# An attention and expert layer in hand-ordered slots: turns behind the third score unit, position columns and expert comparison behind the normalising, tanh table loaded at a slot's start

## The chip, the cores and the metric

One Trainium2 chip, eight cores, one launch. Each core works alone on 2 of the 16 batch rows (512 tokens of 128 channels). The metric is the device time of the slowest core in microseconds. In all texts "core" is one of the eight, and a time in a trace counts from the first instruction of that core.

## What is computed

```python
x = x + layernorm(attention(layernorm(x)))
x = x + layernorm(experts(layernorm(x)))
# attention: 16 heads of 64
q, k = rmsnorm(x @ Wq) * q_rms_w, rmsnorm(x @ Wk) * k_rms_w
gate = softplus(einsum('bthd,hd->bht', k, u / |u|) / 8)
bias = -max(i - j, 0) * softplus(omega)[h] * slope[h] * gate[b, h, i]
attn = softmax(q @ k.T / 8 + bias, causal);  y = (attn @ v) @ Wproj
# experts: 16 routed (4 kept, of 2 groups out of 4, by comparison of scores) and one shared pair
h = silu(x @ gate_w.T) * (x @ up_w.T);  out = sum of combine[t, e] * h @ down_w.T, plus the shared ones
```

## The kernel before

**Slots.** After a prologue each core makes two passes t = 0, 1, one for each batch row's attention, in eight slots m = 0 to 7, one for each pair of heads; a tail ends the second row. "Slot (t, m)" is that place. All five engines run the same lists (`FIRST_SLOTS`, `SECOND_SLOTS`, lines 27 to 47) in order, each its own part of a piece. So the order of the work is written out by hand, and an engine never overtakes a piece in its own queue. A slot holds, for TensorE: the scores of pair m in three units (`scores`, L958 and L966; the third unit has the two smallest key blocks), probabilities times V of the pair before (`pv`, L989), and other pieces between them:

- `tq`, `tk`: the turns (transposes) of q and k of the next pair (L939). ScalarE rounds q and k to a high part (`high_q` L710, `high_k` L715); VectorE makes the low part (`low_q` L1391, `low_k` L1398). The next slot's scores need all four.
- `ty`: the turn of finished outputs (L997), of the pair before last in the first pass; ScalarE copies it to `yT` (L738).
- `qk0`, `qk1`, `v0`, `v1`: projections, four tiles of 512 columns per group of eight heads and kind, three matmuls each (L932 to L934). ScalarE squares (L762) and copies (L752) q and k; VectorE sums the squares (L1405) and, where a group ends, ScalarE takes roots (L674, L676) and VectorE corrects them (L1356 to L1359). V is evicted by VectorE in pass 0 (L1628) and by ScalarE otherwise (L787).
- `al`: the turn of the position columns (L1028), which VectorE makes in `alibi_columns` (11 instructions, L1459 to L1476) from the gates that ScalarE makes in `softplus` (L727 to L731). Scores of heads 0 to 7 and 8 to 15 need one such turn each.
- `xT`, `xnT`, `gl`, `proj`, `route`, `gate`, `up`, `wT`, `wbc`: turns of the normalised rows, gate logits, output projection, routing scores, the experts' two products, the turn of the routing weights and their broadcasts, for the other batch row.

**Banks.** The pieces share four PSUM banks in the order of the lists (`bank`, `free_bank`): a piece waits until the piece four before it has been taken out, which is told in the table `consumed`. For `tq` that is the low part of q, for `tk` the low part of k, for `pv` the normalising (L1380, L1385), for `gate` VectorE's first product (L1583), for `up` its second (L1587). Score units use two pairs of banks in turn: a unit waits for the exponentials (`exps`, L700) of the unit two before it.

**Order within a slot.** TensorE: first and second unit, `pv` of two heads, the pieces "ahead of the third unit", the third unit, the rest. `TURNS_AHEAD` says how many of the turns go ahead, by slot: most times the turns of q and k and of y. ScalarE: exponentials of the units, in the same order (turns of y go behind the third unit's), then in slot 2 of each pass `softplus`, then the rest. POOL: causal masks (L587) on the exponentials, and reciprocal roots of the layer norms. VectorE: normalising of two heads, then the pieces in the list's order; behind `tk` comes the scaling of the q and k of a later pair (`scale_pair`, L1418).

**What stands at slot ends before.** VectorE makes `alibi_columns` at the end of slots (0, 2) and (0, 6) and compares the experts (`route_compare`, `route_experts`, L1535 to L1559) at the end of (1, 5); `route_weights` stands behind the normalising of (1, 6). ScalarE rounds the selector (`sel_rounded`, L668, 96 x 1024) at the end of (0, 3). The table that holds tanh is loaded where the first tanh is, in (1, 4) (L745). All loads from memory are issued by SyncE and ScalarE at the start; the change touches none.

## Time and profile before

| | |
|---|---|
| median of 3 runs | 253.86 us (253.08 to 277.93) |
| the profiled execution's own time | 254.71 us |
| its span on the slowest core (7) | 253.0 us; the eight cores 250.4 to 253.0 |
| TensorE busy | 228.7 us, 90% of the span |
| VectorE, ScalarE, POOL busy | 70%, 56%, 23% |
| chain of work that ended last | TensorE 69%, VectorE 17%, ScalarE 5% |

The profile is of core 7, the slowest. The span is from its first to its last instruction; 1.7 us of the execution lie around it. Matmuls are pipelined, so a busy TensorE is not one at its peak, but an idle one is idle. An instruction's row gives its own duration; ScalarE and VectorE start the next one up to 0.15 us before a row of one ends, so what a queue costs is the distance of two starts.

### The profile page before, as it was taken

What the parts mean: (1) busy time and instruction counts of PE and PEld (TensorE: products, weight loads), DVE (VectorE), ACT (ScalarE), POOL (GpSimd) and SP (SyncE); (2) the same over time, 40 slices, a digit from 0 to 9 for tenths busy, and PEclk for the clock granted to TensorE, in tenths of its full rate; (3) what the DMA queues carried; (4) which work ended last, traced back from release to release, by engine and by line L of the source; (5) the groups of instructions that cost most, each with busy time, mean ns of one, the idle gap of its engine ahead of it and who ended that gap; (6) DMA issues with size and microseconds to landing.
All of it is one profiled execution on the core that took longest, in us unless ns stands there. A gap on an engine that the chain in (4) does not pass through costs nothing.

```text
span 253.0 us, 6675 instructions; the slowest of 8 cores (250.4 to 253.0 us)
## 1 busy us (share of the span) xinstructions
PE 228.7 (90%) x2675; PEld 188.9 (75%) x2675; DVE 176.8 (70%) x494; ACT 142.5 (56%) x309; POOL 58.4 (23%) x114
## 2 busy tenths in 40 slices
PE   0497999996999999799999999899989999999892
PEld 0385677975788787677898788678767888998691
DVE  2669698777667758758726895688985468577943
ACT  3398888682668878349736756935454221425120
POOL 1550763210121320203021322303020213100142
PEclk9999999996799999799999999999999999999997
DMA  4698001000000000000000000000000000000011
GB/s 119 226 300 235 3 0 44 3 3 0 1 3 3 4 1 3 0 3 3 3 0 3 1 3 3 1 3 3 0 3 3 1 3 0 3 0 0 4 41 41
DMA packets 5550, 6.76 MB, mean 27 GB/s; under 512 B 1200, under 2 KB 3632, under 8 KB 5520
## 3 DMA queue, kind: packets, MB, share of 16 engines
q1 hardware_dynamic: 5168, 6.06, 8.3%
q8 instruction: 21, 0.34, 0.6%
q10 hardware_dynamic: 352, 0.28, 0.3%
q14 instruction: 9, 0.07, 0.1%
HBM read 5.82 MB, written 0.52 MB: 25 GB/s over the span
## 4 chain that ended last, share of the span: by engine, by line
PE 69%; DVE 17%; ACT 5%; issue 4%; POOL 2%; DMA 1%; POOLq 0%; DVEq 0%; ACTq 0%
PE ps_scores L958 13%; PE ps_work L989 13%; PE ps_work L932 6%; PE ps_work L933 5%; PE ps_work L934 5%; PE ps_work L939 5%; PE ps_scores L966 3%; PE ps_work L1130 3%; PE ps_work L997 3%; PE ps_work L1070 3%; PE ps_work L1195 2%; PE ps_scores L1139 2%; DMA xin<-in_x 1%; ACT sq L762 1%; DVE th L1583 1%
## 5 line engine op out<-in xcount | busy, mean ns | idle before, releaser
L700 ACT ACTIVATE probs<-ps_scores 128x384 f32<-128x384 f32 (+1 forms) x96 | 43.6, 533 | 27.3 <-PE ps_scores L966 27.2
L587 POOL TENSOR_SCALAR_AFFINE_SELECT probs<-probs 128x384 f32<-128x384 f32 x64 | 30.3, 506 | 115.2 <-ACT probs L700 115.2
L989 PE MATMUL ps_work<-v,probs 128*64 128x66 f32 x1280 | 40.9, 223 | 0.0
L989 PEld LDWEIGHTS ps_work<-v,probs 128*64 128x64 f32 x1280 | 38.7, 138 | 2.8 <-issue 2.7
L958 PE MATMUL ps_scores<-q_lo,k_hi 64*128 64x256 f32 (+2 forms) x128 | 29.1, 449 | 0.1
L1405 DVE TENSOR_REDUCE ssq<-sq 128x8 f32<-128x512 f32 x32 | 21.4, 681 | 9.8 <-ACT sq L762 9.3
L1418 DVE TENSOR_TENSOR qk<-qk,rms 128x512 f32<-128x512 f32 x32 | 23.7, 778 | 0.1
L932 PE MATMUL ps_work<-w_lo,xT_hi 128*128 128x512 f32 x48 | 22.7, 472 | 1.0 <-ACT xT_hi L793 1.0
L958 PE MATMUL ps_scores<-q_hi,k_hi 64*128 64x256 f32 (+2 forms) x128 | 21.3, 327 | 0.0
L958 PE MATMUL ps_scores<-q_hi,k_lo 64*128 64x256 f32 (+2 forms) x128 | 21.2, 327 | 0.0
L762 ACT ACTIVATE sq<-ps_work 128x512 f32<-128x512 f32 x32 | 19.6, 613 | 2.8 <-PE ps_work L934 1.3
L966 PE MATMUL ps_scores<-alibi_queries,alibi_keys 64*128 64x512 bf16 (+3 forms) x128 | 20.5, 314 | 0.0
L933 PE MATMUL ps_work<-w_hi,xT_lo 128*128 128x512 f32 x48 | 20.3, 423 | 0.0
L934 PE MATMUL ps_work<-w_hi,xT_hi 128*128 128x512 f32 x48 | 20.1, 419 | 0.0
L752 ACT ACTIVATE qk<-ps_work 128x512 f32<-128x512 f32 x32 | 19.8, 618 | 0.0
L958 PEld LDWEIGHTS ps_scores<-q_lo,k_hi 64*128 64x128 f32 x128 | 12.9, 197 | 8.5 <-issue 8.0
L939 PE MATMUL ps_work<-consts,qk 128*128 128x128 f32 x128 | 17.6, 279 | 1.6 <-DVE qk L1418 1.6
L710 ACT ACTIVATE q_hi<-ps_work,wqk 128x512 fp32r<-128x512 f32 x16 | 11.0, 690 | 12.7 <-PE ps_work L939 12.7
L1391 DVE SCALAR_TENSOR_TENSOR q_lo<-ps_work,wqk,q_hi 128x512 fp32r<-128x512 f32 x16 | 12.0, 747 | 6.8 <-ACT q_hi L710 6.8
L939 PEld LDWEIGHTS ps_work<-consts,qk 128*128 128x128 f32 x128 | 13.8, 141 | 3.2 <-issue 2.2
L1385 DVE TENSOR_TENSOR y_pair<-ps_work,rsum 128x256 f32<-128x256 f32 x32 | 13.6, 425 | 2.1
L997 PE MATMUL ps_work<-consts,y_pair 128*128 128x128 f32 x60 | 10.1, 298 | 4.5 <-DVE y_pair L1385 4.5
(212 smaller groups left out, 462.8 us busy)
## 6 DMA issues: line engine op xcount, KB each, us to landing
hT<-in_gate_up_T SPq DMA_DIRECT2D x3, 256.0 KB, 7.3
dn<-in_down_T SPq DMA_DIRECT2D x1, 576.0 KB, 9.6
xin<-in_x SPq DMA_DIRECT2D x2, 256.0 KB, 3.7
hT<-in_Wk SPq DMA_DIRECT2D x2, 256.0 KB, 5.9
hT<-in_Wq SPq DMA_DIRECT2D x2, 256.0 KB, 7.5
probs<-in_WkT SPq DMA_DIRECT2D x1, 512.0 KB, 7.3
hT<-in_Wv SPq DMA_DIRECT2D x2, 256.0 KB, 7.6
wp<-in_Wproj SPq DMA_DIRECT2D x1, 512.0 KB, 9.9
```

Of the source, the lines that this page charges most:

```text
L587: last = pool.affine_select(out=v, in_=v, compare_op=ALU.is_ge, fill=0.0, base=0, pattern=[[0, len(cols)], [1, P]], channel_multiplier=-1)
L700: act.activation(pr[2 * (m % 2) + b][:, c0:c0 + n], ps_s[(3 * m + k) % 2][b][:, skipped:skipped + n], ACT.Exp).then_inc(exp_ready, 1)
L762: act.activation(sq[i % 2][:, :], bank(t, kind, i)[:, :], ACT.Square).then_inc(sq_ready, 1)
L932: pe.matmul(dst, lhs_hi, rhs_lo, start=True, stop=False)
L933: pe.matmul(dst, lhs_lo, rhs_hi, start=False, stop=False)
L934: return pe.matmul(dst, lhs_hi, rhs_hi, start=False, stop=True)
L939: last = pe.transpose(dst[:, n * P:(n + 1) * P], tok[:, n, 2 * m:2 * m + 2, :].rearrange("p h d -> p (h d)"), ident[:, :])
L958: pe.matmul(ps_s[n_unit % 2][b][:, c:c + n], lhs[half_of(b), keys], rhs[half_of(b), queries], start=lhs is kh and rhs is ql, stop=False)
L966: last.append(pe.matmul(ps_s[n_unit % 2][b][:, c + n - WIDTH[j]:c + n], alT[m // 4][half_of(b), keys], alQ[half_of(b), m % 4, T - WIDTH[j] ...
L989: last = pe.matmul(y[rows_, i * P:i * P + VW], pr[h % 4][:, at:at + P // 2], vg[g][:, j, c:c + VW], start=(j == 0), stop=(j == i))
L1405: dve.tensor_reduce(ssq[:, 1 - is_k(i), tile_of(i), :], sq[i % 2][:, :].rearrange("p (h d) -> p h d", d=D), AX_X, ALU.add).then_inc(ssq_re ...
L1418: dve.tensor_tensor(tokens, tokens, rms[:, g, :, 1 - is_q, in_group].unsqueeze(3).to_broadcast([P, NT, 2, D]), ALU.mult).then_inc(q_scaled ...
```

## The change

Turns go behind the third score unit, apart from those of the normalised rows (`xT`, `xnT`) and slot (0, 0). ScalarE follows the same order: also `softplus` of slot 2 now stands ahead of the rounding of q and k. In pass 0 the columns are made inside the slot after, behind the scaling, and their turn becomes the slot's last piece. The comparison of experts goes from the end of (1, 5) behind the low part of k in (1, 6), the weights behind that slot's pieces, their turn and the ninth gate and up into (1, 7). ScalarE evicts three of the four tiles of `v1` in pass 0, with waits that keep the count of `v_ready` in order. The selector is rounded at the start of (0, 7) and the table with exp and tanh is loaded at the start of (1, 4).

```diff
--- before.py
+++ after.py
@@ -28,11 +28,11 @@
     [("tq", 1), ("tk", 1), ("qk1", 0), ("qk1", 1), ("qk1", 2)],
     [("tq", 2), ("tk", 2), ("qk1", 3), ("qk1", 4), ("qk1", 5)],
     [("tq", 3), ("tk", 3), ("ty", 0), ("qk1", 6), ("qk1", 7), ("v1", 0)],
-    [("tq", 4), ("tk", 4), ("ty", 1), ("v1", 1), ("al", 1), ("v1", 2), ("v1", 3)],
+    [("tq", 4), ("tk", 4), ("ty", 1), ("v1", 1), ("v1", 2), ("v1", 3), ("al", 1)],
     [("xT", 0), ("tq", 5), ("tk", 5), ("ty", 2), ("qk0", 0), ("qk0", 1), ("qk0", 2)],
     [("tq", 6), ("tk", 6), ("ty", 3), ("qk0", 3), ("qk0", 4), ("qk0", 5)],
     [("tq", 7), ("tk", 7), ("ty", 4), ("gl", 0), ("qk0", 6), ("qk0", 7), ("v0", 0)],
-    [("tq", 0), ("tk", 0), ("ty", 5), ("ty", 6), ("v0", 1), ("al", 0), ("v0", 2), ("v0", 3)],
+    [("tq", 0), ("tk", 0), ("ty", 5), ("ty", 6), ("v0", 1), ("v0", 2), ("v0", 3), ("al", 0)],
 ]
 SECOND_SLOTS = [
     [("tq", 1), ("tk", 1), ("qk1", 0), ("qk1", 1), ("qk1", 2), ("qk1", 3)],
@@ -41,8 +41,8 @@
     [("tq", 4), ("tk", 4), ("ty", 1), ("al", 1), ("v1", 2), ("v1", 3)],
     [("xnT", 0), ("tq", 5), ("tk", 5), ("ty", 2), ("gate", 0), ("up", 0), ("route", 0), ("gate", 1), ("up", 1), ("gate", 2), ("up", 2)],
     [("tq", 6), ("tk", 6), ("ty", 3), ("gate", 3), ("up", 3), ("gate", 4), ("up", 4), ("gate", 5), ("up", 5)],
-    [("tq", 7), ("tk", 7), ("ty", 4), ("gate", 6), ("up", 6), ("wT", 0), ("gate", 7), ("up", 7), ("gate", 8), ("up", 8)],
-    [("ty", 5), ("ty", 6), ("wbc", 0), ("wbc", 1), ("wbc", 2)],
+    [("tq", 7), ("tk", 7), ("ty", 4), ("gate", 6), ("up", 6), ("gate", 7), ("up", 7)],
+    [("ty", 5), ("gate", 8), ("up", 8), ("ty", 6), ("wT", 0), ("wbc", 0), ("wbc", 1), ("wbc", 2)],
 ]
 LAST_SLOT = []
 for slots, before in ((FIRST_SLOTS, False), (SECOND_SLOTS, True), ([LAST_SLOT], True)):
@@ -80,12 +80,10 @@
     return [p for p in SLOTS[t][m] if p[0] != "pv"]
 
 
-TURNS_AHEAD = {0: (2, 2, 3, 3, 4, 3, 3, 3), 1: (2, 3, 3, 3, 4, 3, 3, 0)}
-
-
 def ahead_of_third_unit(t, m):
 
-    return [p for p in others(t, m) if p[0] in ("xT", "xnT", "tq", "tk", "ty")][:TURNS_AHEAD[t][m]]
+    kinds = ("tq", "tk") if (t, m) == (0, 0) else ("xT", "xnT")
+    return [p for p in others(t, m) if p[0] in kinds]
 
 
 def behind_third_unit(t, m):
@@ -104,6 +102,11 @@
     if kind in ("qk1", "v1", "tq", "tk", "al") or kind == "ty" and i < 7 or kind == "pv" and t == 1 and i < 14:
         return 0
     return -1
+
+
+def v_on_scalar(t, kind, i):
+
+    return t != 0 or kind == "v1" and i > 0
 
 
 def nth(t, off, per, i):
@@ -779,11 +782,13 @@
                     act.wait_ge(proj_ready, 1)
                     act.activation(normed[:, :, :].rearrange("p n c -> p (n c)"), bank(t, kind)[:, :],
                                    ACT.Copy).then_inc(proj_copied, 1)
-                if kind in ("v0", "v1") and t != 0:
+                if kind in ("v0", "v1") and v_on_scalar(t, kind, i):
                     g = int(kind[1])
                     act.wait_ge(v_proj, nth(t, off, N_V, g * NT + i))
                     if i == 0 and not first_head(t, off):
                         act.wait_ge(y_ready, nth(t, off, H, HG * (g + 1) - 1 - H))
+                    if (t, kind, i) == (0, "v1", 1) or (t, kind, i) == (1, "v1", 0):
+                        act.wait_ge(v_ready, nth(t, off, N_V, g * NT + i - 1))
                     act.activation(vg[g][:, i, 0:HG * VW].rearrange("p (h d) -> p h d", d=VW)[:, :, 0:D],
                                    bank(t, kind, i)[:, :].rearrange("p (h d) -> p h d", d=D),
                                    ACT.Copy).then_inc(v_ready, 1)
@@ -824,26 +829,26 @@
             def iteration(t):
 
                 for m in range(PAIRS):
+                    if t == 0 and m == 7:
+                        sel_rounded()
+                    if t == 1 and m == 4:
+                        act.preload_act_table_set("exp_and_others")
                     for k in range(3):
                         if k == 2:
                             for kind, i in ahead_of_third_unit(t, m):
-                                if kind != "ty":
-                                    piece(t, kind, i)
+                                piece(t, kind, i)
                         exps(t, m, k, 0)
                         exps(t, m, k, 1)
                     if m == 2:
                         softplus(t, 0, 1)
-                    for kind, i in others(t, m):
-                        if kind == "ty" or (kind, i) in behind_third_unit(t, m):
-                            piece(t, kind, i)
+                    for kind, i in behind_third_unit(t, m):
+                        piece(t, kind, i)
                     for g, is_q in done_in(t, m):
                         roots(t, 1 - g, g, is_q)
                     if t == 0 and m == 6:
                         softplus(t, 1, 0)
                     if t == 0 and 0 <= m - GU_SLOT < len(GU_PIECES):
                         split_gate_up(m - GU_SLOT)
-                    if t == 0 and m == GU_SLOT:
-                        sel_rounded()
 
             def tail():
 
@@ -1620,8 +1625,9 @@
                     gate_times_up(t, off, i)
                 if kind == "wbc":
                     weigh(t, off, i)
-                if kind in ("v0", "v1") and t == 0:
+                if kind in ("v0", "v1") and t == 0 and not v_on_scalar(t, kind, i):
                     g = int(kind[1])
+                    dve.wait_ge(v_ready, nth(t, off, N_V, g * NT + i) - 1)
                     dve.wait_ge(v_proj, nth(t, off, N_V, g * NT + i))
                     if i == 0 and not first_head(t, off):
                         dve.wait_ge(y_ready, nth(t, off, H, HG * (g + 1) - 1 - H))
@@ -1659,8 +1665,6 @@
                 for m in range(PAIRS):
                     for kind, h in pvs(t, m):
                         normalise_head(t, offset(t, kind, h), h)
-                    if t == 1 and m == 6:
-                        route_weights(t, -1, chain)
                     after, pair = divmod(m + 2, PAIRS)
                     late_scale = any(is_q and g == pair // (PAIRS // 2) for g, is_q in done_in(t, m))
                     for kind, i in others(t, m):
@@ -1669,6 +1673,13 @@
                             if t + after < B and not late_scale:
                                 scale_pair(t, after, pair, 1)
                                 scale_pair(t, after, pair, 0)
+                            if t == 0 and m == 3:
+                                alibi_columns(t, 0, 1)
+                            if t == 0 and m == 7:
+                                alibi_columns(t, 1, 0)
+                            if t == 1 and m == 6:
+                                route_compare(t, -1, chain)
+                                route_experts(t, -1, chain)
                             if t == 1 and m == 3:
                                 ln_apply("ln2", normed, rows(x1), t, -1)
                             if t == 1 and m == 2:
@@ -1682,6 +1693,8 @@
                             ln_statistics("lna", rows(normed), t, -1)
                     if t == 1 and m == PROJ_SLOT:
                         ln_apply("lna", normed, rows(normed), t, -1)
+                    if t == 1 and m == 6:
+                        route_weights(t, -1, chain)
                     for g, is_q in done_in(t, m):
                         root_fixed(t, 1 - g, g, is_q)
                     if late_scale:
@@ -1689,10 +1702,6 @@
                         scale_pair(t, after, pair, 0)
                     if m == 1:
                         gate_logits1(t, 0)
-                    if t == 0 and m == 2:
-                        alibi_columns(t, 0, 1)
-                    if t == 0 and m == 6:
-                        alibi_columns(t, 1, 0)
                     if t == 0 and m == 3:
                         ln_apply("ln1", normed, rows(xin), t, 1)
                     if t == 0 and m == GU_SLOT:
@@ -1708,9 +1717,6 @@
                         ln_statistics("ln1", rows(xin), t, 1)
                     if t == 1 and m == 4:
                         route_groups(t, -1, chain)
-                    if t == 1 and m == 5:
-                        route_compare(t, -1, chain)
-                        route_experts(t, -1, chain)
 
             def late_statistics(name, src):
```

## Rows read from the trace of the kernel before

**Rows 1.** Timeline of TensorE, four stops (start, duration, line, operation, [idle before <- releaser])

```profile
59.13 0.69 PE L997 MATMUL ps_work<-consts,y_pair 128*128 128x128 f32 x2 [1.96 <-DVE y_pair L1385]
...
102.56 0.44 PE L997 MATMUL ps_work<-consts,y_pair 128*128 128x128 f32 x2 [1.67 <-DVE y_pair L1385]
...
164.44 0.50 PE L932 MATMUL ps_work<-xnT_lo,gu_hi 128*128 128x512 f32 x1 [0.89 <-DVE th L1583]
...
184.48 0.44 PE L997 MATMUL ps_work<-consts,y_pair 128*128 128x128 f32 x2 [0.90 <-DVE y_pair L1385]
```

**Rows 2.** Timeline of VectorE, slot (0, 3), first and last of 11 column instructions

```profile
56.31 0.18 DVE L1459 SCALAR_TENSOR_TENSOR gz<-gz,gsp 128x32 f32<-128x32 f32 x1
...
58.08 0.44 DVE L1476 TENSOR_TENSOR alibi_tok<-alibi_rest,alibi_tok 128x32 bf16<-128x32 f32 x2
```

**Rows 3.** Timeline of ScalarE, slot (1, 4)

```profile
161.77 1.28 ACT L745 ACT_TABLE_LOAD   x1
```

**Rows 4.** Timeline of VectorE, slots (1, 5) and (1, 6)

```profile
178.53 0.68 DVE L1583 SCALAR_TENSOR_TENSOR th<-th,ps_work 128x512 f32<-128x512 f32 x1
...
179.92 1.22 DVE L1535 TENSOR_TENSOR hT<-r_bi 128x1024 bf16<-128x1024 f32 x1
...
183.71 0.18 DVE L1380 RECIPROCAL rsum<-ps_work 128x4 f32<-128x4 f32 x1
...
186.44 0.74 DVE L1391 SCALAR_TENSOR_TENSOR q_lo<-ps_work,wqk,q_hi 128x512 fp32r<-128x512 f32 x1
```

**Rows 5.** Page, granted clock in 40 slices of the span, in tenths

```profile
PEclk9999999996799999799999999999999999999997
```

**Rows 6.** Windows, core 7, slot (0, 7): length, busy by engine, granted clock, DMA

```profile
95.48:108.81 13.33, 11.66 (x142) 9.06 (x141) 10.54 (x31) 8.00 (x20) 1.49 (x4) 0.87 0.01 2
```

**Rows 7.** Windows, core 3, slot (0, 7)

```profile
94.36:106.27 11.91, 10.25 (x142) 7.96 (x141) 10.51 (x31) 7.88 (x20) 1.89 (x4) 1.00 0.01 1
```

**Rows 8.** Timeline of TensorE, slot (0, 5) to the start of (0, 6)

```profile
76.14 0.50 PE L958 MATMUL ps_scores<-q_lo,k_hi 64*128 64x512 f32 x2
...
77.97 2.55 PE L989 MATMUL ps_work<-v,probs 128*64 128x66 f32 x80
...
80.46 1.09 PE L939 MATMUL ps_work<-consts,qk 128*128 128x128 f32 x8
...
81.92 0.39 PE L958 MATMUL ps_scores<-q_lo,k_hi 64*128 64x256 f32 x2
...
83.07 0.50 PE L932 MATMUL ps_work<-w_lo,xT_hi 128*128 128x512 f32 x1
...
85.37 0.50 PE L958 MATMUL ps_scores<-q_lo,k_hi 64*128 64x512 f32 x2
```

**Rows 9.** Timeline of ScalarE, slot (0, 5) and the start of (0, 6)

```profile
81.15 0.69 ACT L710 ACTIVATE q_hi<-ps_work,wqk 128x512 fp32r<-128x512 f32 x1 [0.64 <-PE ps_work L939]
...
83.18 0.87 ACT L700 ACTIVATE probs<-ps_scores 128x384 f32<-128x384 f32 x2 [0.85 <-PE ps_scores L966]
...
83.94 0.61 ACT L738 ACTIVATE yT<-ps_work 128x512 f32<-128x512 f32 x1
...
88.27 1.83 ACT L700 ACTIVATE probs<-ps_scores 128x512 f32<-128x512 f32 x4
```

**Rows 10.** Timeline of VectorE, slot (0, 5)

```profile
81.87 0.75 DVE L1391 SCALAR_TENSOR_TENSOR q_lo<-ps_work,wqk,q_hi 128x512 fp32r<-128x512 f32 x1 [0.66 <-ACT q_hi L710]
...
83.14 1.28 DVE L1418 TENSOR_TENSOR qk<-qk,rms 128x512 f32<-128x512 f32 x2
```

**Rows 11.** Groups of ScalarE: count | busy us, mean ns of one | idle before

```profile
L668 ACT ACTIVATE sel<-yT 96x1024 fp32r<-96x1024 f32 x1 | 1.0, 1046 | 0.0
...
L727 ACT ACTIVATE gsp<-gz 128x32 f32<-128x32 f32 x4 | 0.9, 222 | 0.0
```

**Rows 12.** Timeline of VectorE, slot (1, 0)

```profile
115.80 1.60 DVE L1418 TENSOR_TENSOR qk<-qk,rms 128x512 f32<-128x512 f32 x2
```

**Rows 13.** Timeline of POOL, slot (1, 0)

```profile
115.96 2.32 POOL L587 TENSOR_SCALAR_AFFINE_SELECT probs<-probs 128x384 f32<-128x384 f32 x4 [8.87 <-ACT probs L700]
```

## The prediction, made before the change was run

> **What bounds the kernel now.** I read the page's shares first, then its chain of waits, then TensorE's timeline slot by slot, then ScalarE's and VectorE's beside it. TensorE is busy nearly throughout, and the chain of waits is TensorE's lines almost everywhere between the prologue and the tail. So a slot lasts as long as TensorE's work in it plus TensorE's own idle time, and the idle time has few places. Between the first slot and the tail it stands still for over a quarter of a microsecond four times: 1.96 us in slot (0, 3), 1.67 in (0, 7), 0.89 in (1, 4) and 0.90 in (1, 6) [rows 1], 5.42 us in all. In the first two VectorE works at position columns, 56.31 to 58.52, a chain of 2.21 us [rows 2], while the turn of the outputs waits for a normalising queued behind it. In (1, 4) a table load of 1.28 us stands ahead of the first tanh [rows 3]. In (1, 6) the comparison of experts, 179.92 to 183.71, stands ahead of a normalising [rows 4]. The page's row of granted clock dips behind the first two stops [rows 5]: from 2.4 GHz towards 1.2. The second dip is core 7's (0.87 over a slot of 13.33 us); core 3, with the same work, kept 1.00 and took 11.91 [rows 6, 7]. Such a fall costs 1.42 us.
>
> **The model slot.** Slot (0, 5) has no stop. From the start of its first scores at 76.14: probabilities times V from 1.83, turns from 4.32, third score unit from 5.78, three projections from 6.93, next slot at 9.23 [rows 8]. So the turns of q, k and y take 1.46, the third unit 1.15, a projection 0.77. In the new order the third unit is 4.32 to 5.47, the turns end at 6.93, the first projection at 7.70. No TensorE work is added.
>
> What moves is the chain behind the turns. ScalarE starts the third unit's exponentials 1.26 after that unit's start (83.18 against 81.92), so at 5.58, and its next instruction 0.76 later [rows 8, 9]. Rounding of q now stands behind them: 6.34. VectorE's low part of q starts 0.72 after it, at 7.06, lasts 0.75, ends at 7.81; scaling starts 1.27 after the low part's start, at 8.33, when the low part of k is done too [rows 9, 10]. Before, the low part of q ended at 6.48. All this is 1.33 later, while TensorE's projections stand where they stood.
>
> **The parts, as TensorE's waits.** A piece needs the bank of the piece four before it.
>
> *Ring.* The second projection behind q, k, y takes q's bank: ready at 7.70, it waits until 7.81. 0.11 in (0, 4) and (0, 5): +0.22. Zero to 0.3 are the bounds, since each duration may differ by a tenth; where the pieces differ, I count below.
>
> *Softplus.* In slots (0, 2) and (1, 2) three dependent instructions, 0.222 each [rows 11], stand behind the exponentials and now ahead of rounding q. The second projection waits 0.11 + 0.67 = 0.78, twice: +1.56. It is nothing only if the gate logits let them run earlier, and the order of the queue excludes that.
>
> *Columns in (0, 3).* VectorE's order is low q, low k, scaling (1.28), columns (2.21): 8.33, 9.61, 11.82 [rows 2, 10]. TensorE has three V projections before the columns' turn: 6.93 + 0.11 + 2.31 = 9.35. So it waits 2.47 there; with the 0.11, 2.58 in place of 1.96: +0.62. The stop at the outputs' turn is gone, as the normalising now follows probabilities times V directly, but the columns' turn itself is late next. Three evictions of V go from VectorE to ScalarE; their banks aren't asked for before the next slot and ScalarE idles for the columns too: nothing, at most 0.62 for one pass if that cover were gone.
>
> The scaling can cost up to 1.60: that was so in (1, 0), where POOL's masks ran beside it and took 2.32 [rows 10, 12, 13]. In the new order the masks follow exponentials that begin at 5.58, 2.75 ahead of scaling; I take 1.28. The Trainium skill ("SBUF — State Buffer", section "Who interferes with whom") says that a VectorE instruction with two SBUF inputs and a GpSimd instruction that reads SBUF exclude each other on a shared port, the later one blocked in full. By that rule 1.28 holds here; without it two scalings of 1.60 would add 0.64 to the sum. The rows fit the rule in kind, not in size: a pair delayed by 0.32 was not held for a whole mask.
>
> *Rounding of the selector and columns in (0, 7).* Where a group of projections ends, ScalarE's queue is behind: the next slot's exponentials start 2.90 after its first scores (88.27 against 85.37) [rows 8, 9], much alike in (0, 6), (0, 7) and (1, 1). The selector's 1.05 [rows 11] now stands ahead of them in (0, 7): 3.95, and the first unit's two, half of 1.83 and a tenth, done at 4.97. The third unit needs that bank at 4.32 now, not 5.78, and waits 0.65. Four turns (1.95) end at 8.07; the first V projection waits for low q, 8.46: 0.39. The columns are ready at 11.82 + 0.65 = 12.47, TensorE is there at 8.46 + 2.31 = 10.77: 1.70. Sum 2.74 against 1.67: +1.07.
>
> *Slot (1, 1).* In (1, 0) four chunks are squared through two buffers, so ScalarE's third square waits for VectorE's first sum, and VectorE is up to 1.33 later. Between 0 and 1.33 passes on; I take 0.9, nearer the upper end, as the sums stand directly behind scaling. The exponentials start at 3.80, the bank is free at 4.82 where the third unit wants it at 4.32: 0.5, with ring +0.6.
>
> *Slot (1, 3).* Between y's turn and V stands only the columns' turn (at most 0.49), so V waits for low q from 7.42 to 7.81: +0.4.
>
> *Slot (1, 4).* Even begun 1.0 into the slot, the load (1.28) and the first unit's two exponentials (1.02) end by 3.3, and the third unit, behind the xn turn, asks for their bank at 4.8: hidden, with 1.5 of cover. The stop of 0.89 goes. Next late are the up projections: 0.11 for low q's bank, then about 0.2 for the first product (scaling to 10.10, as the xn turn adds 0.49; product 0.68 [rows 4], TensorE there by 10.6): −0.6.
>
> *Slot (1, 5).* Ring 0.11; the sixth projection needs the first product, 9.61 + 0.68 = 10.29, and comes at 10.12: +0.3.
>
> *Slots (1, 6), (1, 7).* No scaling here, so the comparison starts at 8.33 and takes 3.79: 12.12; products of two projections, 0.68 for the first, 1.39 a pair, stand behind it [rows 4]. TensorE's slot ends at 10.12 and the next probabilities times V would start 1.83 later, at 11.95, in the bank that the first product frees at 12.80: 0.85. From there: 2.49, 1.15, turn 0.49, gate and up 1.54, turn 0.49, weights' turn 0.49: 19.45. Weights and both normalisings (2.73 [rows 4]) end at 17.6, in time. But the broadcast waits for ScalarE's copies, of y (0.61) and then of the weights (0.6), until 20.2: 0.75. With ring 0.11, and 0.90 gone: +0.8.
>
> No DMA is moved; POOL's masks come earlier and wait for nothing new.
>
> **Sum.** 0.22 + 1.56 + 0.62 + 1.07 + 0.6 + 0.4 − 0.6 + 0.3 + 0.8 = 5.0. The profiled execution took 254.71 (span 253.0 and 1.7 around it): 259.7. The median of the runs is 0.85 lower: 258.9. That core paid for a clock fall in (0, 7), which more idle time there makes likelier in any run, so I stand between them: 259.3.
>
> **Rivals.** *All four stops go* (the other side): the columns are done by the time TensorE reaches their turn. 253.86 − 5.42 = 248.4, and with core 7's fall 247.0. For it: the normalising does get clear of the columns and of the comparison. Against: it is decided where low q starts, 7.06; the columns would have to be ready 2.47 earlier than VectorE's queue allows. 0.06.
>
> *Stops only change places*: the columns and the last two slots go as worked out, +0.62 + 1.07 − 0.6 + 0.8 = 1.9, but the small waits (ring, softplus, exponentials, 0.1 to 0.8 each) are covered: 255.8. For it: they rest on differences of tenths, and ScalarE idles before both turns and exponentials [rows 9]. Against: each is the order within one queue. 0.34.
>
> *Clock*: the longer stops in (0, 3) and (0, 7), and a new one in (1, 7), bring about two more falls at 1.42: 262.1. For it: dips stand behind the two longest stops; against: stops of 0.9 show none. 0.14.
>
> **How the numbers follow.** The forecast has 0.46, its own range 257 to 261.5. Two per cent of 253.86 is 5.08, about what a measurement of this kernel can tell from no change: slower begins at 258.9. Of the forecast 0.29 lies above and 0.17 below. Faster 0.06; same 0.34 + 0.17 = 0.51; slower 0.29 + 0.14 = 0.43. The range, 254 to 263, takes in the second rival, most of the third, and the scaling's upper price.
>
> **What would show it.** Right: TensorE idle about 2.5 before the columns' turn in (0, 3) and 1.7 in (0, 7), ended by VectorE's columns; 0.8 before the second projection in (0, 2) and (1, 2), ended by low q; 0.85 before probabilities times V in (1, 7); no stop at the outputs' turn; no table load between exponentials and tanh in (1, 4). Wrong: VectorE's columns done before TensorE needs them, or third score units that never wait.

## The result, and the profile after

The kernel after takes 258.68 us (median; 258.01 to 259.82), the kernel before beside it 253.79: a ratio of 1.0204, 95% interval 1.0179 to 1.023. One of the four executions of before took 277.93; the ratios, here and below, leave out such slow executions. So after is slower beyond doubt, but whether by 2% is open, as the interval lies on both sides of it. The forecast was 259.3. The profiled execution of after took 258.09, its slowest core is core 0.

```profile
span 256.4 us, 6680 instructions; the slowest of 8 cores (254.8 to 256.4 us)
PE 226.6 (88%) x2675; PEld 187.0 (73%) x2675; DVE 172.1 (67%) x491; ACT 143.4 (56%) x312; POOL 52.1 (20%) x114
...
PEclk9999999999999999999999999999999999999898
```

TensorE has the same 2675 matmuls and is busy for no longer; the span grew, so it stands idle more. Its timeline shows where (core 0; in brackets the idle time before an instruction and what ended it):

```profile
51.95 0.50 PE L937 MATMUL ps_work<-w_lo,xT_hi 128*128 128x512 f32 x1 [0.79 <-DVE q_lo L1396]
...
65.40 0.38 PE L1033 MATMUL ps_work<-ident_bf,alibi_tok 128*128 128x128 bf16 x4 [2.36 <-DVE alibi_tok L1481]
...
100.20 0.39 PE L963 MATMUL ps_scores<-q_lo,k_hi 64*128 64x256 f32 x2 [0.50 <-ACT probs L703]
...
103.74 0.50 PE L937 MATMUL ps_work<-w_lo,xT_hi 128*128 128x512 f32 x1 [0.42 <-DVE q_lo L1396]
...
107.76 0.38 PE L1033 MATMUL ps_work<-ident_bf,alibi_tok 128*128 128x128 bf16 x4 [1.65 <-DVE alibi_tok L1481]
...
122.42 0.39 PE L963 MATMUL ps_scores<-q_lo,k_hi 64*128 64x256 f32 x2 [0.52 <-ACT probs L703]
...
143.91 0.50 PE L937 MATMUL ps_work<-w_lo,xT_hi 128*128 128x512 f32 x1 [0.79 <-DVE q_lo L1396]
...
152.67 0.50 PE L937 MATMUL ps_work<-w_lo,xT_hi 128*128 128x512 f32 x1 [0.64 <-DVE q_lo L1396]
...
192.31 2.55 PE L994 MATMUL ps_work<-v,probs 128*64 128x66 f32 x80 [0.81 <-DVE th L1588]
...
199.70 0.47 PE L1103 MATMUL ps_work<-wT,sel 96*128 96x512 f32 x1 [0.82 <-ACT wT L817]
```

None of the four stops of before [rows 1] is left: no row of the outputs' turn has idle time before it, none of (1, 4) waits for a product. Ten stand in their place. In the order of the rows TensorE waits for low q behind softplus in (0, 2); for the columns in (0, 3); in (0, 7) for the exponentials behind the selector, for low q and for the columns; for the exponentials in (1, 1); for low q behind softplus in (1, 2); for low q in (1, 3); in (1, 7) for the product behind the comparison and for the copy of the weights. With 0.15 or 0.16 at the ring's places, all stops between the first slot and the tail come to 10.4, against 5.4 before.

VectorE in (0, 3), to be read against [rows 2, 10]:

```profile
60.58 0.75 DVE L1396 SCALAR_TENSOR_TENSOR q_lo<-ps_work,wqk,q_hi 128x512 fp32r<-128x512 f32 x1 [1.98 <-ACT q_hi L713]
...
61.85 1.28 DVE L1423 TENSOR_TENSOR qk<-qk,rms 128x512 f32<-128x512 f32 x2
63.05 0.18 DVE L1464 SCALAR_TENSOR_TENSOR gz<-gz,gsp 128x32 f32<-128x32 f32 x1
...
64.81 0.44 DVE L1481 TENSOR_TENSOR alibi_tok<-alibi_rest,alibi_tok 128x32 bf16<-128x32 f32 x2
```

The slot begins at 53.53. Low q starts 7.05 into it, after VectorE sat idle for 1.98, while first TensorE did the third unit and then ScalarE its exponentials:

```profile
59.10 0.87 ACT L703 ACTIVATE probs<-ps_scores 128x384 f32<-128x384 f32 x2 [2.36 <-PE ps_scores L971]
```

Then low k, scaling and columns run without a gap, and TensorE goes on with the columns' turn at 65.40.

ScalarE in (1, 4), against [rows 3]: the load now ends before the first exponentials, and the first tanh has none ahead of it.

```profile
154.99 1.28 ACT L835 ACT_TABLE_LOAD   x1
156.29 1.85 ACT L703 ACTIVATE probs<-ps_scores 128x512 f32<-128x512 f32 x4
...
162.71 0.63 ACT L748 ACTIVATE th<-ps_work 128x512 f32<-128x512 f32 x1
```

VectorE in (1, 6), against [rows 4]: three instructions of comparison, and only then the product whose bank the probabilities times V of (1, 7) want at 191.50 (192.31 less its wait of 0.81).

```profile
187.77 1.22 DVE L1540 TENSOR_TENSOR hT<-r_bi 128x1024 bf16<-128x1024 f32 x1
...
190.31 1.22 DVE L1564 TENSOR_REDUCE r_ek<-hT 128x64 f32<-128x1024 bf16 x1
191.57 0.69 DVE L1588 SCALAR_TENSOR_TENSOR th<-th,ps_work 128x512 f32<-128x512 f32 x1
```

**The clock.** Windows of slot (0, 4), first of core 0, then of core 2 (columns as in [rows 6]):

```profile
65.72:75.75 10.03, 9.88 (x140) 7.73 (x139) 5.66 (x13) 7.93 (x17) 1.51 (x4) 1.00 0.01 2
```

```profile
64.81:76.39 11.58, 11.42 (x139) 8.97 (x137) 5.66 (x13) 8.03 (x17) 1.52 (x4) 0.85 0.01 1
```

Core 2 fell from 2.4 to 1.2 GHz for a part of this slot, behind the stop of 2.36 (its mean granted clock is 0.85), and paid 1.55; core 0 did not. That is what "fall" means below. Apart from such falls every slot of these two kernels is as long on one core as on the others, to some hundredths. So a slot's length (from the start of its first scores to that of the next slot's), on a core without a fall in it, is the clean measure of each term.

### The profile page after: what moved, and what is told of

The parts are those of the page before. It is cut to its first block, busy times and chain, and to the rows that moved or that the text cites. A ratio compares the mean times of both kernels' runs of the same rounds, so it can differ in the third digit from the quotient of the medians.

```text
span 256.4 us, 6680 instructions; the slowest of 8 cores (254.8 to 256.4 us)
## 1 busy us (share of the span) xinstructions
PE 226.6 (88%) x2675; PEld 187.0 (73%) x2675; DVE 172.1 (67%) x491; ACT 143.4 (56%) x312; POOL 52.1 (20%) x114
## 4 chain that ended last, share of the span: by engine, by line
PE 61%; DVE 18%; ACT 11%; issue 6%; DMA 2%; POOL 1%; POOLq 0%; ACTq 0%; DVEq 0%
PE ps_work L994 14%; PE ps_scores L963 13%; PE ps_work L937 6%; PE ps_work L939 4%; PE ps_work L938 4%; DVE q_lo L1396 4%; ACT probs L703 4%; PE ps_scores L971 4%; PE ps_work L1135 3%; ACT q_hi L713 3%; PE ps_work L1075 3%; DMA probs<-in_k_rms_w 2%; PE ps_work L1200 2%; PE ps_scores L1144 2%; DVE qk L1423 1%
## 5 line engine op out<-in xcount | busy, mean ns | idle before, releaser
L590 POOL TENSOR_SCALAR_AFFINE_SELECT probs<-probs 128x384 f32<-128x384 f32 x64 | 24.3, 414 | 111.2 <-ACT probs L703 111.2
L963 PE MATMUL ps_scores<-q_lo,k_hi 64*128 64x256 f32 (+2 forms) x128 | 28.4, 440 | 1.1 <-ACT probs L703 1.0
L1423 DVE TENSOR_TENSOR qk<-qk,rms 128x512 f32<-128x512 f32 x32 | 22.1, 730 | 0.1
L963 PE MATMUL ps_scores<-q_hi,k_hi 64*128 64x256 f32 (+2 forms) x128 | 20.7, 319 | 0.0
L938 PE MATMUL ps_work<-w_hi,xT_lo 128*128 128x512 f32 x48 | 19.6, 409 | 0.0
L937 PEld LDWEIGHTS ps_work<-w_lo,xT_hi 128*128 128x128 f32 x48 | 9.5, 199 | 10.1 <-DVE q_lo L1396 7.2
L1385 DVE RECIPROCAL rsum<-ps_work 128x4 f32<-128x4 f32 x32 | 5.7, 178 | 11.6 <-PE ps_work L994 11.5
```

The lines of the kernel that those rows point to most:

```text
L590: last = pool.affine_select(out=v, in_=v, compare_op=ALU.is_ge, fill=0.0, base=0, pattern=[[0, len(cols)], [1, P]], channel_multiplier=-1)
L937: pe.matmul(dst, lhs_hi, rhs_lo, start=True, stop=False)
L938: pe.matmul(dst, lhs_lo, rhs_hi, start=False, stop=False)
L963: pe.matmul(ps_s[n_unit % 2][b][:, c:c + n], lhs[half_of(b), keys], rhs[half_of(b), queries], start=lhs is kh and rhs is ql, stop=False)
L1423: dve.tensor_tensor(tokens, tokens, rms[:, g, :, 1 - is_q, in_group].unsqueeze(3).to_broadcast([P, NT, 2, D]), ALU.mult).then_inc(q_scaled ...
```

## The experiments

Each is timed beside the kernel before, on the same chip.

**The turns alone**, in the kernel before:

```diff
-    return [p for p in others(t, m) if p[0] in ("xT", "xnT", "tq", "tk", "ty")][:TURNS_AHEAD[t][m]]
+    kinds = ("tq", "tk") if (t, m) == (0, 0) else ("xT", "xnT")
+    return [p for p in others(t, m) if p[0] in kinds]
```

> The kernel before with one edit: the turns of q, k and y go behind the third score unit; columns, softplus, selector, experts and table load stay where they were. Theory A (the loss of the change is order within the queues, and the moved turns cost only the small waits): 0.79 each in (0, 2) and (1, 2), about 0.15 each at the ring's places, 0.5 in (1, 1), 0.6 in (1, 3); against that y's turn is asked for 1.0 later, so the stop of 1.96 in (0, 3) shrinks to about 1.0, 1.67 in (0, 7) to 0.6, 0.90 in (1, 6) to nothing. Sum near 0: 252.5 to 255. Theory B (turns behind the third unit are themselves what costs, the whole of the change's loss): 257 to 259, with stops that the columns do not explain.

Measured: 253.40, ratio 0.9974 (0.9945 to 1.0003). It is theory A's time, but not by all of its steps. Three stops of TensorE (core 0), in (0, 3), (0, 7) and (1, 6):

```profile
61.32 0.50 PE L933 MATMUL ps_work<-w_lo,xT_hi 128*128 128x512 f32 x1 [0.20 <-DVE k_lo L1399]
...
99.65 1.27 PE L998 MATMUL ps_work<-consts,y_pair 128*128 128x128 f32 x8 [0.52 <-DVE y_pair L1386]
...
184.34 0.50 PE L933 MATMUL ps_work<-xnT_lo,gu_hi 128*128 128x512 f32 x1 [1.28 <-DVE q_lo L1392]
```

In (0, 3) even the 1.0 that I expected is gone, as TensorE comes 0.87 later out of (0, 2) and VectorE does not. In (1, 6) 1.28 came that I had not seen: there VectorE computes the weights ahead of low q. By slot lengths the small waits cost what they cost in after ((0, 2) +0.87, (0, 4) +0.38, (0, 5) +0.23, (1, 1) +0.68, (1, 2) +0.87, (1, 3) +0.58, (1, 5) +0.59), the two long stops give 2.9 back and (1, 4) 0.25. All in all the path is 1.0 longer, and falls of the clock are fewer: 56 of 80 cores kept a mean clock of 0.994 or more, as cores without a fall do in the profiles, against 38 of 152 of the kernel before. So the turns, with the columns left where they were, do no measurable harm to the time.

**The columns alone**, in the kernel before (the turn `("al", 1)`, `("al", 0)` last in the lists too):

```diff
+                            if t == 0 and m == 3:
+                                alibi_columns(t, 0, 1)
+                            if t == 0 and m == 7:
+                                alibi_columns(t, 1, 0)
...
-                    if t == 0 and m == 2:
-                        alibi_columns(t, 0, 1)
-                    if t == 0 and m == 6:
-                        alibi_columns(t, 1, 0)
```

> The kernel before with one edit: the columns of the first pass are made behind the scaling of (0, 3) and (0, 7) and their turn is the last piece of the slot; the turns stay ahead of the third unit. Theory A: low q starts 1.33 earlier than in the kernel after, so the columns are done about 10.5 into the slot, and TensorE waits for them 1.25 in (0, 3) and 0.75 in (0, 7), in place of 1.96 and 1.67 at y's turn: 252 to 252.5. Theory B (the columns' new place costs nothing by itself, only the turns do): no stop at the columns' turn, 250.5. Theory C (any stop at this place costs a clock fall as before): 253.5 to 254 with falls on all cores.

Measured: 252.36, ratio 0.9923 (0.9896 to 0.995). The stops are longer than the 1.25 and 0.75 that I expected:

```profile
63.12 0.38 PE L1028 MATMUL ps_work<-ident_bf,alibi_tok 128*128 128x128 bf16 x4 [1.73 <-DVE alibi_tok L1476]
...
103.59 0.38 PE L1028 MATMUL ps_work<-ident_bf,alibi_tok 128*128 128x128 bf16 x4 [1.47 <-DVE alibi_tok L1476]
```

VectorE, and below it POOL, show where most of that comes from. Beside the masks two small column instructions took 0.51 and 0.45 in place of the 0.18 and 0.19 they took without, and the whole chain of columns takes 2.82, not 2.21.

```profile
60.16 0.51 DVE L1459 SCALAR_TENSOR_TENSOR gz<-gz,gsp 128x32 f32<-128x32 f32 x1
60.70 0.21 DVE L1461 TENSOR_TENSOR w_gate<-gz,w_alibi 128x32 f32<-128x32 f32 x1
60.94 0.45 DVE L1464 TENSOR_TENSOR w_gate<-w_gate,consts 128x32 f32<-128x32 f32 x1
```

```profile
59.69 1.90 POOL L587 TENSOR_SCALAR_AFFINE_SELECT probs<-probs 128x384 f32<-128x384 f32 x4 [7.96 <-ACT probs L700]
```

By slot lengths this edit takes 0.75 off the path. So in (0, 3) and (0, 7) each of the two edits gains alone, 2.9 and 0.75, and the two together (with the selector's 0.56 taken off) lengthen these slots by 0.6. The turns make low q 1.3 later, and the columns stand behind low q.

**The columns directly behind the normalising**, in the kernel after:

```diff
                     for kind, h in pvs(t, m):
                         normalise_head(t, offset(t, kind, h), h)
+                    if t == 0 and m == 3:
+                        alibi_columns(t, 0, 1)
+                    if t == 0 and m == 7:
+                        alibi_columns(t, 1, 0)
...
-                            if t == 0 and m == 3:
-                                alibi_columns(t, 0, 1)
-                            if t == 0 and m == 7:
-                                alibi_columns(t, 1, 0)
```

> The kernel after with one edit: VectorE makes the columns of (0, 3) and (0, 7) directly behind the normalising and ahead of the low part of q, the rest as it is. Theory A: the stops of 2.36 and 1.65 at the columns' turn vanish, low q is about 0.3 later and gives 0.3 back twice: -3.4, near 255.3. Theory B (VectorE's total work in these slots is the bound, whatever the order): the 4 us come back at the V projections or the next slot's scores, 258 to 259.

Measured: 255.40, ratio 1.0047 (1.0022 to 1.0072). Both stops at the columns' turn are gone; low q is later in their place, 0.78 and 0.82 against 0.15 and 0.42 in after:

```profile
62.10 0.50 PE L937 MATMUL ps_work<-w_lo,xT_hi 128*128 128x512 f32 x1 [0.78 <-DVE q_lo L1396]
...
102.59 0.50 PE L937 MATMUL ps_work<-w_lo,xT_hi 128*128 128x512 f32 x1 [0.82 <-DVE q_lo L1396]
```

The waits for low q are 0.6 and 0.4 longer, not 0.3, but by slot lengths 3.1 of the loss goes, by the order of one queue and with no work taken away. Theory B falls.

**Softplus behind the rounding of q and k**, in the kernel after:

```diff
-                    if m == 2:
-                        softplus(t, 0, 1)
                     for kind, i in behind_third_unit(t, m):
                         piece(t, kind, i)
+                        if m == 2 and kind == "tk":
+                            softplus(t, 0, 1)
```

> The kernel after with one edit: in slots (0, 2) and (1, 2) ScalarE's three softplus instructions stand behind the rounding of q and k, not ahead of it. Theory A: the stops of 0.79 in these two slots shrink to about 0.15: -1.3, near 257.4. Theory B (they come from low q's own chain behind the third unit's exponentials): still 0.7 and more, 258.7.

Measured: 257.32, ratio 1.0117 (1.0079 to 1.0156), and the two stops are as at the other places where a projection takes q's bank:

```profile
49.91 0.50 PE L937 MATMUL ps_work<-w_lo,xT_hi 128*128 128x512 f32 x1 [0.16 <-DVE q_lo L1396]
...
141.25 0.50 PE L937 MATMUL ps_work<-w_lo,xT_hi 128*128 128x512 f32 x1 [0.16 <-DVE q_lo L1396]
```

**The selector back at the end of (0, 3)**, in the kernel after:

```diff
-                    if t == 0 and m == 7:
-                        sel_rounded()
...
+                    if t == 0 and m == GU_SLOT:
+                        sel_rounded()
```

> The kernel after with one edit: the selector is rounded at the end of (0, 3), as in the kernel before. Theory A (its 1.05 stands ahead of the exponentials of (0, 7)): the stop of 0.50 at the third unit of (0, 7) goes and the stop of 0.42 at low q shrinks to 0.15; the columns' wait there ends with VectorE's chain, which starts half a microsecond earlier too, so the stop of 1.65 stays within 0.3: -0.5 to -0.9 in slot (0, 7). Theory B (ScalarE's backlog from (0, 6) makes these waits): they stay.

Measured: 257.02 (median of two times, 255.94 and 258.11; ratio 1.0133, 1.0088 to 1.0178). Slot (0, 7) is 12.20 long, not 12.76. The 0.50 at the third unit is gone; low q's wait stays, so that part of theory A was wrong: it doesn't come from the selector. By the lists the second output turn puts the first V projection on q's bank; no run moved that turn.

```profile
102.07 0.50 PE L937 MATMUL ps_work<-w_lo,xT_hi 128*128 128x512 f32 x1 [0.43 <-DVE q_lo L1396]
...
106.09 0.38 PE L1033 MATMUL ps_work<-ident_bf,alibi_tok 128*128 128x128 bf16 x4 [1.65 <-DVE alibi_tok L1481]
```

**The columns behind the V evictions**, for the clock, in the kernel before (the turns last in the lists and the old places removed, as with the columns alone):

```diff
+                        if t == 0 and m == 3 and (kind, i) == ("v1", 3):
+                            alibi_columns(t, 0, 1)
+                        if t == 0 and m == 7 and (kind, i) == ("v0", 3):
+                            alibi_columns(t, 1, 0)
```

> The kernel before with the columns of (0, 3) and (0, 7) made behind the last V eviction of the slot, and their turn last; turns ahead of the third unit. It differs from the run with the columns behind the scaling by the length of two stops only: about 2.9 each, in place of 1.73 and 1.47. Theory A (a clock fall is not made likelier by a longer stop): +2.6 on cores without a fall, about half of the cores of all executions with one, as there; near 255. Theory B (the longer the stop, the likelier the fall, which the prediction's clock step said): nearly every core falls in (0, 3) or (0, 7), and the median is 256 to 257.

Measured: 257.46, ratio 1.015 (1.011 to 1.019), both stops 3.00:

```profile
64.14 0.38 PE L1028 MATMUL ps_work<-ident_bf,alibi_tok 128*128 128x128 bf16 x4 [3.00 <-DVE alibi_tok L1476]
...
107.69 0.58 PE L1028 MATMUL ps_work<-ident_bf,alibi_tok 128*128 128x128 bf16 x4 [3.00 <-DVE alibi_tok L1476]
```

Theory B, and a little beyond it: of 32 cores in four executions none kept a mean clock of 0.994 or more; with stops of 1.73 and 1.47 it was 29 of 56. (That was on another chip; beside it the kernel before kept 38 of 152, here 13 of 80.) Of the 5.1 between the two kernels 2.8 are the longer slots, 12.83 and 13.00 in place of 11.56 and 11.48; the rest I put down to the falls.

**The comparison back at the end of (1, 5)**, weights and their turn as before, in the kernel after:

```diff
-    [("tq", 7), ("tk", 7), ("ty", 4), ("gate", 6), ("up", 6), ("gate", 7), ("up", 7)],
-    [("ty", 5), ("gate", 8), ("up", 8), ("ty", 6), ("wT", 0), ("wbc", 0), ("wbc", 1), ("wbc", 2)],
+    [("tq", 7), ("tk", 7), ("ty", 4), ("gate", 6), ("up", 6), ("wT", 0), ("gate", 7), ("up", 7), ("gate", 8), ("up", 8)],
+    [("ty", 5), ("ty", 6), ("wbc", 0), ("wbc", 1), ("wbc", 2)],
...
+                    if t == 1 and m == 5:
+                        route_compare(t, -1, chain)
+                        route_experts(t, -1, chain)
```

> The kernel after with one edit: comparison, weights, their turn and the ninth gate and up as in the kernel before. Theory A (the comparison ahead of the products in (1, 6) makes the two stops of (1, 7)): the stops of 0.81 and 0.82 in (1, 7) vanish; low q of (1, 6) is late instead by 1.28, as with the turns alone: about -0.5 in all. Theory B (the stops of (1, 7) come from the turns behind the third unit): they stay.

Measured: 256.57 and 261.35, too few times for an interval; the trace, of the first, says more. Both stops of (1, 7) are gone, TensorE waits 1.29 for low q in (1, 6) instead (core 0), and from (1, 5) on the path is 0.5 shorter.

```profile
188.10 0.50 PE L937 MATMUL ps_work<-xnT_lo,gu_hi 128*128 128x512 f32 x1 [1.29 <-DVE q_lo L1396]
```

**The four stops taken out of the kernel before, without the rest of the change:**

```diff
-    [("tq", 7), ("tk", 7), ("ty", 4), ("gate", 6), ("up", 6), ("wT", 0), ("gate", 7), ("up", 7), ("gate", 8), ("up", 8)],
-    [("ty", 5), ("ty", 6), ("wbc", 0), ("wbc", 1), ("wbc", 2)],
+    [("tq", 7), ("tk", 7), ("ty", 4), ("gate", 6), ("up", 6), ("gate", 7), ("up", 7), ("gate", 8), ("up", 8)],
+    [("wT", 0), ("ty", 5), ("ty", 6), ("wbc", 0), ("wbc", 1), ("wbc", 2)],
...
-TURNS_AHEAD = {0: (2, 2, 3, 3, 4, 3, 3, 3), 1: (2, 3, 3, 3, 4, 3, 3, 0)}
+TURNS_AHEAD = {0: (2, 2, 3, 2, 4, 3, 3, 2), 1: (2, 3, 3, 3, 4, 3, 2, 0)}
...
+                    if t == 1 and m == 4:
+                        act.preload_act_table_set("exp_and_others")
```

(`route_weights` also goes behind the pieces of (1, 6).)

> The kernel before with four edits: in (0, 3), (0, 7) and (1, 6) only y's turn goes behind the third unit (the turns of q and k stay ahead); the columns and the comparison stay at the ends of the slots before; the weights stand behind the pieces of (1, 6) and their turn first in (1, 7); the table is loaded at the start of (1, 4). Theory A (each stop of before was one wait in one queue and can be taken out without the change's new waits): (0, 3) 10.1 long, (0, 7) 10.9, (1, 4) 13.0, (1, 6) 12.3; 4.7 less on a core without a clock fall, fewer falls, 247 (246 to 249). Theory B (taking a stop out only moves it): 252 to 254, with new stops in the slots behind.

Measured: 248.78, ratio 0.9793 (0.9771 to 0.9815). (0, 7), (1, 4) and (1, 6) came out at 10.88, 12.83 and 11.28, where 10.9, 13.0 and 12.3 were expected; the tail, which now has the weights' turn, is 0.5 longer. In (0, 3) y's turn still waits 0.82, so that slot is 10.88, not 10.1: TensorE isn't late out of (0, 2) here, as it was with all turns moved. By slot lengths the path is 4.5 shorter than before.

```profile
59.86 0.66 PE L999 MATMUL ps_work<-consts,y_pair 128*128 128x128 f32 x4 [0.82 <-DVE y_pair L1387]
```

**The same, with the columns inside the slot:** y's turn ahead again in (0, 3) and (0, 7), the columns between the low part of k and the scaling, their turn last in the lists:

```diff
+                            if t == 0 and m == 3:
+                                alibi_columns(t, 0, 1)
+                            if t == 0 and m == 7:
+                                alibi_columns(t, 1, 0)
                             if t + after < B and not late_scale:
                                 scale_pair(t, after, pair, 1)
```

> The kernel of the four edits, in which y's turn of (0, 3) and (0, 7) is ahead of the third unit again and the columns are made there between the low part of k and the scaling, their turn last. Theory A (in the kernel after it was what stood ahead of the columns on VectorE, scaling and the late low q, that made the wait, not their place inside the slot): the columns are 1.28 earlier than with the columns behind the scaling and turns ahead, where TensorE waited 1.73 and 1.47; now 0.4 or less and 0.2, in place of 0.82 and 0.52 at y's turn: 0.6 to 0.8 less than the kernel of the four edits. Theory B (inside the slot the columns are late whatever stands ahead of them): stops of 1 us or more at their turn, 249 to 250.

Measured: 247.34, ratio 0.9753 (0.972 to 0.9786), the fastest here. The stops at the columns' turn (core 7) are 0.65 and 0.30, the first a quarter of a microsecond over what I expected; the two slots are 10.47 and 10.31 long, 1.0 less together:

```profile
63.49 0.38 PE L1030 MATMUL ps_work<-ident_bf,alibi_tok 128*128 128x128 bf16 x4 [0.65 <-DVE alibi_tok L1478]
...
102.79 0.38 PE L1030 MATMUL ps_work<-ident_bf,alibi_tok 128*128 128x128 bf16 x4 [0.30 <-DVE alibi_tok L1478]
```

So the columns' place inside the slot is sound; it was what stood ahead of them in the kernel after that made the wait.

## Why the prediction was right, and where it was not

| term | forecast | slot lengths, after less before |
|---|---|---|
| ring, (0, 4) and (0, 5) | +0.22 | +0.37 +0.21 |
| softplus, (0, 2) and (1, 2) | +1.56 | +0.85 +0.87 |
| columns, (0, 3) | +0.62 | +0.3 |
| (0, 7) | +1.07 | +0.85 |
| (1, 1) | +0.6 | +0.68 |
| (1, 3) | +0.4 | +0.58 |
| (1, 4) | −0.6 | −0.67 |
| (1, 5) | +0.3 | +0.60 |
| (1, 6), (1, 7), tail | +0.8 | +0.5 |
| the others | 0 | −0.1 |
| sum | +5.0 | +5.1 |

Every core of before had a fall in (0, 3): its 13.30 there is taken less the 1.42 of one [rows 6, 7], an estimate of 11.9. The tail's lengths are of cores without a fall in it, 65.15 and 61.6. Whole spans say something more, 6.2, between the cores that kept a mean clock of 0.994 or more (254.63, six of after, against 248.45, 74 of before); so the 5.1 isn't known to its last tenth.

*The path: right in the main.* Low q at 7.06 into the slot was 7.05; the stops at the columns' turn, forecast 2.47 and 1.70, are 2.36 and 1.65; softplus 0.78, measured 0.79; third unit of (0, 7) 0.65, measured 0.50; before probabilities times V in (1, 7) 0.85, measured 0.81; before the broadcasts 0.75, measured 0.82. The runs bear the causes out one by one for columns, softplus, selector and comparison. Of the 5.1 the turns alone are 1.0, the columns alone −0.75, the selector 0.56, the comparison 0.5 and the load −0.4 (no run has it alone; (1, 4) is 13.67 with the turns alone, 13.24 in after): some 4.2 is the meeting of turns and columns, in (0, 3) and (0, 7). The waits for the exponentials in (1, 1) and for low q in (1, 3) were seen in the trace, in after and with the turns alone, and not taken out by a run of their own.

*Four sizes were off.* The ring's 0.11 a slot is 0.21 and 0.37, beyond its bounds of zero to 0.3. TensorE in (0, 3) of after shows why: a wait also breaks the overlap of one matmul with the next.

```profile
60.60 0.39 PE L938 MATMUL ps_work<-w_hi,xT_lo 128*128 128x512 f32 x1
60.84 0.40 PE L939 MATMUL ps_work<-w_hi,xT_hi 128*128 128x512 f32 x1
61.39 0.50 PE L937 MATMUL ps_work<-w_lo,xT_hi 128*128 128x512 f32 x1 [0.15 <-DVE q_lo L1396]
```

Without a wait the starts are 0.24 apart, with one of 0.15 they are 0.55 apart. (1, 5) cost twice its 0.3: besides such a place the fifth projection, which by the banks is the one that needs the first product (the prediction says the sixth), starts 0.42 behind the matmul ahead of it, with no idle time in its row. Against these (0, 3) and the last two slots came out 0.3 lower each. That the sum fits to 0.1 is partly luck.

*The port: right value.* Scaling in (0, 3) took 1.28, behind masks that are done before it starts (59.66 to 61.15). Where masks ran beside VectorE's columns, small instructions with two inputs in SBUF were longer, by 0.33 and 0.26 (0.51 for 0.18 and 0.45 for 0.19 above). In after POOL's 64 masks take 24.3 in all, against 30.3 before. The prediction held the row of 2.32 [rows 13] against the rule of the Trainium skill ("SBUF — State Buffer", section "Who interferes with whom"), by which the port is taken for one instruction and the later one is blocked that long. That row counts four masks, 0.58 each: a hold of 0.32 lies within one of them. So the rows of before fit in size too, and the 0.33 and 0.26 here lie within one mask of 0.48 (1.90 for four). These rows agree with the rule.

*The clock step: wrong.* The forecast was set 0.4 above the median's 258.9, since more idle time in (0, 7) should make falls there likelier, and a rival counted on about two more. In the profiled execution of after no core fell in (0, 7), in spite of 2.57 of idle time there in place of 1.67; four fell behind the stop of 2.36 and four in the tail. In that of before all eight fell in (0, 3), three of them at about twice the price (14.84 long, 2.95 more; core 7, from which the prediction takes its 1.42, is one of them), one in (0, 7), two in the tail. The 2.57 is three stops, none over 1.65; behind one stop of 3.00 in (0, 7), in the run with the columns behind the V evictions, six cores of eight fell. So a longer single stop can do what the step said, and more idle time in pieces did not. Falls are also why the profiled spans differ by 3.4 only: core 7 of before carried 4.4 of falls, core 0 of after 1.6, and its first slot began 1.05 later; 5.1 − 4.4 + 1.6 + 1.05 = 3.35. Over the executions whose clocks are on record and which the ratios use, cores without a fall are about as rare in both: 74 of 312 cores of before kept a mean clock of 0.994 or more, 6 of 32 of after. So no effect of the clock on the median is to be seen, and 258.9 would have been the better number.

*The rivals.* That the four stops go came true to the letter, and the time was on the other side, as waits further down VectorE's queue took their place: the point on which the prediction let this rival hang, low q at 7.06, decided it. That the small waits would be covered is refuted by the two runs on softplus and selector.

## What to carry to other kernels

When an instruction chain is moved behind another on a queue, find when the chain in front of it starts: two moves that each gain in a slot can cost together there, if the one delays what the other now waits for. A stop of TensorE is taken out at the least price by moving only what stops (here y's turn, or the columns ahead of work that nobody waits for), not everything of its kind. An order that waits for a bank costs the overlap of the matmuls too: here waits of 0.15 and 0.16 made their slots 0.37 and 0.21 longer, so such a place is worth more than the idle time that its row shows.

## What was not expected of the hardware

How long TensorE stands still doesn't by itself tell whether the clock falls. Falls in the profiled executions, of eight cores each, behind the long stop of (0, 3):

| what TensorE did before the stop | stop, us | cores that fell |
|---|---|---|
| probabilities times V and the turns of q and k (before) | 1.96 | 8 |
| three V projections (columns alone) | 1.73 | 1 |
| three V projections (after; softplus, selector, comparison moved) | 2.36 | 4; 5, 2, 5 |
| three V projections (columns behind the V evictions) | 3.00 | 5 |

With the same work ahead of it the stop of 1.73 was followed by fewer falls than those of 2.36 and 3.00, which don't differ clearly; yet the shorter stop behind the turns was followed by the most. The stop of 1.02 in the tail, alike in all kernels, was followed by a fall on none to six cores of eight. Which core falls in which execution stays open. A fall cost 1.3 to 1.6 in most slots, and about twice that on some cores (2.95 above, 2.6 on two cores behind the second stop of 3.00).
